# A cap for every slot, seven PSUM units per graph, and new queue orders in a graph network kernel

### What does this kernel compute?

```python
h = relu(adj @ (x  @ W0 + b0)); h = relu(adj @ (h @ W1 + b1)); h = relu(adj @ (h @ W2 + b2))
x = layernorm(x + (h @ Wout + bout) * nodemask)
h_mod[n, m] = W_pre.T @ [x[n]; x[m]] + b_pre            # a row for every pair (n, m)
mean = sum_m(adj * h_mod) / deg;  var = sum_m(adj * h_mod**2) / deg - mean**2;  std = sqrt(var + eps)
mx = max over m with adj > 0 of h_mod;  mn = min over m with adj > 0 of h_mod
m = [mean, mx, mn, std];  m_all = [m, m * log_deg / c, m * c / log_deg]
x = layernorm(x + [x, m_all] @ W_post + b_post)
```

### What does the change do?

Each slot has a cap of its own where two neighbouring slots shared one. The units are cut anew: seven in place of eight. With seven, the bank of a unit depends on the graph too. The one-hots of the last five slots are written by one comparison with a constant tensor of slot numbers. One-hots hold 1.0 in place of 0.5, and the scale of the low part follows (a one read as bf16 is 2^-7). The order of each engine's turn is set anew, and the flag on VectorE is split into two steps.

```diff
-    PAIRS = 7
-    SLOTS = 2 * PAIRS
-    CAPS = (128, 128, 120, 64, 24, 8, 4)
-    WHOLE = 2
+    SLOTS = 14
+    CAPS = (128, 128, 128, 128, 112, 88, 60, 36, 20, 12, 8, 4, 4, 4)
+    WHOLE, TAIL = 4, 9
-    SORTED_UNITS = (((64, 83, 6),), ((83, 102, 6),), ((102, 120, 6),), ((24, 40, 8),), ((40, 56, 8),),
-                    ((8, 17, 10), (120, 128, 4)), ((17, 24, 10), (4, 8, 12)), ((56, 64, 8), (0, 4, 14)))
+    SORTED_UNITS = (((112, 128, 4), (0, 4, 14)), ((60, 81, 6),), ((36, 54, 7),),
+                    ((81, 88, 6), (54, 60, 7), (8, 12, 10)), ((88, 112, 5),), ((20, 36, 8),), ((12, 20, 9), (4, 8, 11)))
-    HALF = 0.5
-    LO = 2.0 ** 14
+    LO = 2.0 ** 7
-        onehot = sb("onehot", [P, 2, NH, SLOTS, NH, P], f16)
+        onehot = sb("onehot", [P, 2, SLOTS, NH, NH, P], f16)
+        numbers = sb("numbers", [P, SLOTS - TAIL, NH * NH, CAPS[TAIL]], f16)
...
+        def bank_of(b, u):
+            return (UNITS * b + u if isinstance(b, int) else u) % BANKS
...
                     for h in range(NH):
-                        dst = pS[u % BANKS][:, at:at + w]
-                        oh = onehot[:, par, h, 0:k, :, c0:c1]
+                        dst = pS[bank_of(b, u)][:, at:at + w]
+                        oh = onehot[:, par, 0:k, h, :, c0:c1]
...
                 for k in slots:
-                    c = P if full else CAPS[k // 2]
-                    v.tensor_scalar(onehot[:, par, :, k, :, 0:c],
+                    c = P if full else CAPS[k]
+                    v.tensor_scalar(onehot[:, par, k, :, :, 0:c],
                                     code[:, cat, :, :].rearrange("p h (k c) -> p h k c", k=NH)[:, :, :, 0:c],
-                                    float(RANK0 + k + 1), HALF, ALU.is_equal, ALU.mult).then_inc(onehot_ready, 1)
+                                    float(RANK0 + k + 1), None, ALU.is_equal).then_inc(onehot_ready, 1)
+            def tail_onehots(b):
+                cat, c = b % CODES, CAPS[TAIL]
+                dve.wait_ge(slot_done, slots_at(b - 1, -1, False))
+                dve.wait_ge(code_ready, b + 1)
+                dst = onehot[:, b % 2, TAIL:SLOTS, :, :, 0:c].rearrange("p k h n c -> p k (h n) c")
+                codes = code[:, cat, :, :].rearrange("p h (n c) -> p (h n) c", n=NH)[:, None, :, 0:c]
+                v.tensor_tensor(dst, codes.to_broadcast([P, SLOTS - TAIL, NH * NH, c]), numbers[:, :, :, :], ALU.is_equal)\
+                    .then_inc(onehot_ready, SLOTS - TAIL)
...
-            def make_flag():
+            def find_excess():
...
+            def copy_flag():
                 dve.wait_ge(over_summed, 1)
...
-            every_turn(dve, turn, make_flag)
+            every_turn(turn, {B + 2: find_excess, B + 4: copy_flag})
```

More of the change, by code:

```diff
@@ L307, in gcn_pna_program @@
         N_GCN_W = 8
-        N_CONST = 25
+        N_CONST = 31
         poolstep = sem("poolstep")
@@ L325, in spot, with every_turn @@
             return b % n if par is None else par
-        def every_turn(eng, turn, flag_step=None):
+        def every_turn(turn, flag_steps={}):
             for t in range(-1, B + 6):
-                if flag_step and t == B + 2:
-                    flag_step()
+                if t in flag_steps:
+                    flag_steps[t]()
                 turn(t)
@@ L689, in turn @@
             def turn(t):
-                if live(t - 1):
-                    agg1(t - 1)
                 if live(t - 4):
-                    slots(t - 4, 7)
+                    turn_best(t - 4)
                 if live(t):
                     agg0(t)
[L696 to L699, removed]
+                if live(t - 1):
+                    msg_2(t - 1)
                 if live(t - 3):
                     slots(t - 3, 1)
[L702 to L705, removed]
+                    slots(t - 3, 2)
                 if live(t):
+                    count(t)
                     rank(t)
@@ L709, in turn @@
                     turn_ms(t - 4)
-                if live(t):
-                    count(t)
-                    h1(t)
                 if live(t - 2):
                     turn_x1(t - 2)
+                if live(t):
+                    h1(t)
                 if live(t - 1):
                     agg2(t - 1)
[L717 to L720, removed]
                 if live(t - 3):
@@ L724, in turn @@
                     uv(t - 2)
+                if live(t):
+                    sum_places(t)
                 if live(t - 4):
@@ L734, in turn @@
                     turn_adj(t + 1)
+                if live(t):
+                    turn_perm(t)
+                if first(t):
+                    constants()
                 if live(t - 2):
@@ L738, in turn @@
                     slots(t - 3, 5)
-                if live(t):
-                    number(t)
-                if live(t - 3):
                     slots(t - 3, 6)
                 if live(t):
-                    turn_perm(t)
+                    agg1(t)
+                    number(t)
+                if live(t - 2):
+                    slots(t - 2, 0)
             def sum_over():
@@ L772, in one_round @@
                 finish(v, full=True)
-            every_turn(pe, turn, sum_over)
+            every_turn(turn, {B + 3: sum_over})
             every_round(pe, one_round)
@@ L826, in copy_permT @@
                 act.wait_ge(ms_turned, past(b - PERMS + 1))
-                af(permT[:, pat, :, :].rearrange("p h n -> p (h n)"), pR_rows, ACT.Copy, scale=1.0 / HALF)\
+                af(permT[:, pat, :, :].rearrange("p h n -> p (h n)"), pR_rows, ACT.Copy)\
                     .then_inc(permT_copied, 1)
@@ L968, in turn @@
             def turn(t):
-                if first(t):
-                    constants()
+                if live(t):
+                    copy_adjT(t)
                 if live(t - 2):
                     sd_1(t - 2)
-                if live(t - 4):
-                    std(t - 4)
+                if live(t - 3) and (t - 3) % 2 == 1:
+                    log_deg(t - 3, 2, slice(0, 2))
                 if live(t - 1):
-                    copy_permT(t - 1)
                     relu2(t - 1)
-                if live(t - 6):
-                    store(t - 6)
+                if live(t - 3):
+                    scale_q(t - 3)
                 if live(t - 1):
                     copy_code(t - 1)
-                if live(t - 3):
-                    scale_q(t - 3)
+                if live(t - 2):
+                    norm1(t - 2)
                 if live(t):
                     copy_agg0(t)
-                if live(t - 2):
-                    norm1(t - 2)
                 if live(t - 3):
@@ L991, in turn @@
                     copy_ranks(t)
-                if live(t - 3) and (t - 3) % 2 == 1:
-                    log_deg(t - 3, 2, slice(0, 2))
+                if live(t - 5):
+                    sd_2(t - 5)
                 if live(t - 2):
@@ L997, in turn @@
                     copy_msT(t - 4)
+                if live(t - 6):
+                    store(t - 6)
                 if live(t):
@@ L1001, in turn @@
                     relu3(t - 1)
+                if first(t):
+                    constants()
+                if live(t - 3):
+                    scale_uc(t - 3)
                 if live(t - 2):
@@ L1004, in turn @@
                 if live(t - 5):
-                    sd_2(t - 5)
-                if live(t - 3):
-                    scale_uc(t - 3)
+                    norm2(t - 5)
+                if live(t - 2):
+                    high_part(t - 2)
                 if live(t - 4):
                     scale_post(t - 4)
[L1010 to L1015, removed]
+                if live(t):
+                    copy_permT(t)
+                if live(t - 3):
+                    std(t - 3)
             def one_round(v, par, k, graph, r):
@@ L1043, in one_round @@
                 store(v, par, graph)
-            every_turn(act, turn)
+            every_turn(turn)
             every_round(act, one_round)
@@ L1063, in _ @@
             v.memset(ones[:, :], 1.0).then_inc(consts_set, 1)
-            v.memset(limits[:, :, 0:2 * WHOLE + 1], float(P)).then_inc(consts_set, 1)
-            for t in range(WHOLE, PAIRS):
-                v.memset(limits[:, :, 2 * t + 1:2 * t + 3], float(CAPS[t])).then_inc(consts_set, 1)
+            v.memset(limits[:, :, 0:WHOLE + 1], float(P)).then_inc(consts_set, 1)
+            for s in range(WHOLE, SLOTS):
+                v.memset(limits[:, :, s + 1:s + 2], float(CAPS[s])).then_inc(consts_set, 1)
             v.memset(limits[:, :, KEYS - 1:KEYS], 0.0).then_inc(consts_set, 1)
@@ L1235, in take_best @@
                     v.tensor_reduce(best1[:, par, :, c0:c1],
-                                    pS[u % BANKS][:, at:at + w].rearrange("p (k n c) -> p n c k", n=NH, c=c1 - c0),
+                                    pS[bank_of(b, u)][:, at:at + w].rearrange("p (k n c) -> p n c k", n=NH, c=c1 - c0),
                                     AX, ALU.max).then_inc(best_taken, 1)
@@ L1297, in turn @@
```

(60 more changed lines are left out.)

### What did one profiled run look like?

How to read it: one execution, slowest core, us unless ns; L and a number is a source line. 1 busy time by engine, 2 the same in 40 slices (tenths; PEclk the granted TensorE clock), 3 DMA queues, 4 the chain that set the end, 5 groups by cost and what they waited for, 6 DMA issues and landing times.

```text
span 475.4 us, 14359 instructions
## 1 busy us (share of the span) xinstructions
PE 447.3 (94%) x3972; PEld 405.0 (85%) x3972; DVE 422.1 (89%) x1992; ACT 363.3 (76%) x1139; POOL 207.0 (44%) x433
## 2 busy tenths in 40 slices
PE   2899999999999999999999999999999999999772
PEld 1688998899999989999998989999998999998652
DVE  2389999999999999999999899999999999999971
ACT  2366778788797878888797888879787887978562
POOL 2014543454455354544535444454535444554631
PEclk9999999999999999999999999999999999999996
DMA  3221001111110011111101111110011110000000
GB/s 100 59 57 30 22 10 34 35 35 35 36 29 26 17 34 37 33 35 36 30 8 35 35 35 35 36 35 16 27 30 36 35 34 13 5 5 8 13 6 17
DMA packets 28248, 14.19 MB, mean 30 GB/s; under 512 B 19333, under 2 KB 28166, under 8 KB 28166
## 3 DMA queue, kind: packets, MB, share of 16 engines
q1 hardware_dynamic: 19462, 11.12, 8.4%
q10 hardware_dynamic: 8704, 2.10, 1.9%
HBM read 11.12 MB, written 2.10 MB: 28 GB/s over the span
## 4 chain that ended last, share of the span: by engine, by line
PE 88%; DVE 6%; SPq 2%; issue 2%; ACT 1%; DMA 0%; POOL 0%; POOLq 0%; DVEq 0%; ACTq 0%
PE pS L640 11%; PE pS L641 11%; PE pG L495 6%; PE pG L474 6%; PE pG L510 5%; PE pU L618 5%; PE pC L685 4%; PE pC L686 4%; PE pU L605 4%; PE pG L480 4%; PE pG L521 3%; PE pG L502 3%; PE pG L486 3%; PE pC L674 3%; PE pC L672 3%; PE pT L461 3%
## 5 line engine op out<-in xcount | busy, mean ns | idle before, releaser
L1235 DVE TENSOR_REDUCE best<-pS 128x38 f32<-128x456 f32 (+8 forms) x352 | 169.9, 506 | 6.8 <-PE pS L641 6.6
L640 PE MATMUL pS<-onehot,vhi 128*128 128x228 f16 (+8 forms) x704 | 129.5, 240 | 4.2 <-DVE best L1235 4.2
L641 PE MATMUL pS<-onehot,vlo 128*128 128x228 bf16 (+8 forms) x704 | 126.9, 240 | 0.0
L1222 DVE TENSOR_SCALAR onehot<-code 128x512 f16<-128x512 f16 (+5 forms) x448 | 91.7, 258 | 0.0
L640 PEld LDWEIGHTS pS<-onehot,vhi 128*128 128x128 f16 x704 | 69.8, 99 | 10.4 <-DVE best L1235 3.3
L641 PEld LDWEIGHTS pS<-onehot,vlo 128*128 128x128 f16 x704 | 66.7, 97 | 12.4
L1482 POOL TENSOR_TENSOR ms<-ru,q 128x128 f32<-128x128 f32 x32 | 14.6, 455 | 97.8 <-ACT ru L907 97.8
L1454 POOL TENSOR_TENSOR vfull<-vv,shift 128x128 f32<-128x128 f32 x32 | 14.7, 459 | 85.0 <-ACT vv L869 84.9
L474 PE MATMUL pG<-adjT,xa 128*65 128x256 f32 x128 | 34.0, 389 | 3.4 <-DMA boutb<-in_L_gnn_bout_dram 3.4
L495 PE MATMUL pG<-adjT,msg 128*128 128x256 f32 x128 | 35.0, 396 | 0.0
L618 PE MATMUL pU<-vv,adjT 128*128 128x129 f32 x256 | 33.8, 275 | 0.0
(11 more groups left out here) (163 smaller groups left out, 1299.5 us busy)
## 6 DMA issues: line engine op xcount, KB each, us to landing
adjn<-in_adj_dram SPq DMA_DIRECT2D x32, 256.0 KB, 2.9
xa<-in_x_dram SPq DMA_DIRECT2D x32, 64.0 KB, 1.9
out_dram<-zo ACTq DMA_DIRECT2D x32, 64.0 KB, 1.7
bias<-in_L_gnn_b_dram SPq DMA_DIRECT2D x2, 64.0 KB
Wst<-in_L_gnn_W_post_dram SPq DMA_DIRECT2D x2, 48.0 KB
Wmx<-in_L_gnn_W_post_dram SPq DMA_DIRECT2D x2, 48.0 KB
W1s<-in_L_gnn_W_dram SPq DMA_DIRECT2D x1, 64.0 KB
W2s<-in_L_gnn_W_dram SPq DMA_DIRECT2D x1, 64.0 KB
```

Source lines behind the costliest of these rows:

```text
L640: mm(dst, vhi[:, par, h, :], oh, start=True, stop=False)
L641: ins = mm(dst, vlo[:, par, h, :], oh.bitcast(bf16), start=False, stop=True)
L1222: v.tensor_scalar(onehot[:, par, :, k, :, 0:c], code[:, cat, :, :].rearrange("p h (k c) -> p h k c", k=NH)[:, :, :, 0:c], float(RANK0 + k ...
L1235: v.tensor_reduce(best1[:, par, :, c0:c1], pS[u % BANKS][:, at:at + w].rearrange("p (k n c) -> p n c k", n=NH, c=c1 - c0), AX, ALU.max).th ...
```

### How long did it take before?

| what | before |
|---|---|
| time, median of 3 runs | 479.27 us (477.31 to 480.01) |
| time of the profiled execution | 477.19 us |
| its span | 475.4 us |
| TensorE matmul busy | 447.3 us (94%) |
| VectorE busy | 422.1 us (89%) |
| ScalarE busy | 363.3 us (76%) |
| GpSimd busy | 207.0 us (44%) |
| granted TensorE clock, mean | 0.991 |
| share of the chain that ended last | PE 88%, DVE 6% |

### Faster or slower?

Change in run time: -0.6%.

The changed kernel takes 476.52 us (median; 475.1 to 477.15) against 479.52 us for the kernel before, now from four runs in place of the three of the table above: a ratio of 0.994, with a 95% interval of 0.9913 to 0.9967. The time lies outside the predicted range, and the gain is a quarter of the 12 us that the prediction added up.

The account below looks back on a forecast made before the run. The prediction took TensorE to bound the kernel: 479.3 us less 9.8 for columns and 2.5 for small TensorE waits, the drain and the flag gave about 467 us, 8 times in 10 between 459 and 475.

Parts of the forecast that it names:

- off the path: VectorE, from about 94% to 89% busy: its savings should only remove small TensorE waits, perhaps 1 us in all.
- the columns: Slot matmuls on TensorE: 736 fewer streamed columns, 0.31 us per graph, 9.8 us over 32 graphs, all on the path.
- the drain: End of the kernel: one unit less there, together with the flag perhaps 1 to 2 us.
- the flag: VectorE: the flag no longer stops it, together with one unit less at the end perhaps 1 to 2 us.
- VectorE's relief: Less VectorE work per graph: 0.38 us from maxima, some 0.6 us from one-hots; busy from about 94% to 89%.
- The forecast share: VectorE's busy share, forecast to go from about 94% to 89%.
- The maxima: VectorE maxima shrink by 368 elements at 1.04 ns, 0.38 us.
- The one-hots: VectorE: five small ones become one operation of 0.35 us, and slots 4 to 8 shrink, together some 0.6 us.
- The rival: First unit ahead of next turn's first aggregation: TensorE waits 0.87 us per graph for low part, 497 us; slower 0.09.

### Why was the prediction wrong?

**Main cause.** The new orders put a wait on the path that the prediction had no term for. In every second turn ScalarE loads a table for the logarithm and then, 1.28 us long, one for the square root of the second layer norm. VectorE needs that square root for `factors2` (the factors of that norm), which the change moved from behind the permutation to near the head of the turn, ahead of most one-hots and of the permutation. VectorE stands there for 1.50 us and makes the permutation late, and TensorE sits idle for it at `turn_perm` (which transposes it), a step that the change moved forward by four steps. Such a turn takes 14.26 us where its neighbour takes 13.42 us, and there are 13 of them. With `factors2` alone moved behind the next six steps of VectorE, all turns in the steady part of the loop took 13.42 us and the kernel 464.4 us; with the logarithm left out, so that no table is loaded in the loop, and all orders as changed, they took 13.42 us too and the kernel 465.4 us. The changed kernel took 476.5 us. So this wait, with the slower VectorE operations that came with it, cost 11 to 12 us. The Trainium skill, page "ScalarE: Activation LUTs", section "What ACT_TABLE_LOAD costs", says that a switch to another set of functions is an instruction of about 1,283 ns, and its section "Table sets: the hidden batching unit" lists logarithm and square root under different sets; the trace has the same 1,283 ns in the 31 loads for this logarithm and this square root.

**The step that failed** was the one that put VectorE "off the path" and let it "only remove the few small waits of TensorE for it, perhaps 1 us in all". The sum had terms for the columns, the VectorE work, the drain and the flag; what the new places of the steps cost was put at nothing. In its place the runs showed a new wait of TensorE for VectorE: 0.84 us in each of 13 turns. TensorE was indeed the limit before. But each engine works through its steps in a fixed order, and VectorE has to be in time at every hand-over. Before, it was busy for 47.21 of 50 us, which leaves some 0.8 us in a turn of 13.6 us; in the changed kernel it was busy for 44.47 us, which leaves some 1.1 us of a turn of 13.42 us. Both are estimates from the means of that window, and a step that waits 1.50 us for another engine uses up more than either. The ScalarE timeline of before showed the table loads, and the new VectorE order showed `factors2` near its head; the two weren't put together.

**What was right: the columns.** The prediction gave the units 0.31 us a graph and, with smaller terms, 467 us for the whole. With the new caps, units and one-hots alone, in the old orders, the kernel took 466.0 us. From each unit's first matmul to the step behind it the slot matmuls took 3.42 us a turn before (0.38 + 0.43 + 0.44 + 0.47 + 0.45 + 0.43 + 0.41 + 0.41) and 3.12 us with seven units, in the old orders (0.43 + 0.52 + 0.41 + 0.44 + 0.41 + 0.42 + 0.49): 0.30 us less. The whole turn went from 13.65 us on average to 13.38 us. That this is close to the columns alone is partly luck: a turn in which TensorE didn't wait fell only from 13.58 to 13.38 us, since some other matmuls became longer (see the end), and the rest is a TensorE wait for VectorE of 0.14 us in every second turn of before, which went away. Over the whole span the loop gave 8.8 us, the end 3.6 us, and the start took 0.7 us.

**The drain** was put at 1 to 2 us with the flag: in that same kernel, which kept the flag in one step, the time behind the last third aggregation fell by 3.6 us (43.6 to 40.0), in the changed kernel by 2.3 us.

**VectorE's relief** came out smaller, and mattered less, than the prediction said: 0.9 to 1.0 us a graph was forecast, and its busy time fell by 17.4 us in 32 graphs (422.1 to 404.7), 0.54 us each. With `factors2` moved back behind six steps it fell by only 7.2 us (to 414.9), and that kernel took 464.4 us. The forecast share, 94% to 89% busy, was met by the changed kernel in the window from 200 to 250 us only while TensorE and VectorE waited; with `factors2` moved back VectorE is busy there for 47.35 of 50 us. The maxima gave more than was promised (169.9 to 153.6 us, 0.51 us a graph against 0.38). The one-hots gave 4.5 us (91.7 to 87.2 us with the new comparison), 0.14 us a graph against some 0.6: those of 448 and 352 elements took 395 and 384 ns on average in the changed kernel, more than one of 512 with 335 ns. The permutations went from 15.0 to 24.8 us. In the traces the long ones lie beside work of GpSimd: a permutation took 0.40 us with GpSimd idle (new units, old orders) and 1.04 us in the long turn with GpSimd busy throughout. But a pair of 512-element one-hots took 0.49 us with GpSimd busy most of that time, and no run isolated this.

**The rival** that was named, the low part of the values coming too late for the first unit, did not occur. In the long turn that was read, GpSimd had written it by 219.57 us (0.73 us from 218.84), and the first unit started at 223.26 us, 3.7 us later. The wait that came was one for VectorE instead.

### What carries over to other kernels?

When queues are reordered, follow each moved step to what it waits for on the other engine, in the rarest kind of turn as well: here only every second turn has the table loads, and the mean hid them. A small operation that needs a result from another engine belongs where that result is long ready, behind the work that others wait for, and a step that only feeds the next stage (here the turn of a permutation) is better not moved toward its producer while that producer has little to spare; the last is argued from the order, since no run moved that step back alone. Look at the lengths of single turns: 13.42 and 14.26 us side by side told at once that something periodic, and not the matmuls, was in the way.

### What was not expected of the hardware?

A table load was 1,283 ns and no more. In the changed kernel the copy of the ranks ended at 213.01 us, the load ran from 213.02 to 214.30 us, and the square root began at 214.31 us. The Trainium skill, page "ScalarE: Activation LUTs", section "What ACT_TABLE_LOAD costs", adds about 1,380 ns for a drain at each switch; no such time stands around these loads, and here the measurement decides.

In these traces some groups of f32 matmuls took longer right behind short matmuls. The two aggregations of the neighbours' sums (`sum_neighbours`, eight matmuls) took 0.95 us directly behind the turn of the permutation, and 0.89 to 0.90 us behind `turn_adj`, where they stood before and in the old orders with the new units. `finish` took 1.38 us behind the 32-column matmuls of `sum_places` and 1.30 us behind `uv`. `uv` itself took 0.72 us behind an 80-column unit and 0.66 us behind one of 256 columns. Together that is 0.20 us in a turn of the changed kernel; with `h1` 0.08 us shorter, now that it no longer stands behind the one-column matmuls of `count`, and the first aggregation of messages 0.02 us longer, it accounts for the short turns gaining only 0.16 us over 13.58 us when the slots gave 0.30 us. These are readings of traces; no run isolated them.

Taking work off ScalarE went with a slightly longer time: with the logarithm left out of the kernel before, no table is loaded in the loop, and it took 480.2 us against 479.2 us, 0.5% more (interval 0.2% to 0.8%). Every second turn became 13.97 us where it was 13.72 us, and TensorE waits there for VectorE ahead of a slot unit:

```profile
223.18 0.24 PE L640 MATMUL pS<-onehot,vhi 128*128 128x140 f16 x1 [0.22 <-DVE best L1235]
```

Small VectorE operations ahead of it were longer in that turn (0.50 us for `x<-key` where the turn before has 0.16). What slowed them stays open.
